# A new order of each engine's work in a turn of an attention and routed feed-forward kernel

## The chip, the cores and the metric

The kernel runs on one core of one Trainium2 chip. The metric is the device time of one execution in microseconds (us). Engines are named as in the profile: PE (TensorE), DVE (VectorE), ACT (ScalarE), POOL (GpSimd) and SP (SyncE, which here only issues DMAs).

## The reference

```python
# x, ctx: (64, 64, 128); 16 heads of 8
q = layernorm(x) @ Wq.T + bq
k, v = ctx @ Wk.T + bk, ctx @ Wv.T + bv
x = x + softmax(q k^T / sqrt(8)) v @ Wo.T + bo      # in each of 64 sequences; |i-j| <= 64 masks nothing
h = layernorm(layernorm(x)) * gamma + beta
w1, w2 = ternary(w1), ternary(w2)                    # rounded to -1, 0, 1 times a mean
shared = silu(h @ sw1.T) @ sw2.T
probs = softmax(h @ router_w.T)                      # 8 experts; the best one is taken
x = x + shared + max(probs) * (silu(h @ ew1[best].T) @ ew2[best].T)
```

## The kernel before

The 4096 tokens are 16 chunks of 256, each of two tiles of 128 tokens (tile T = 2c and 2c+1 for chunk c, two sequences in a tile). The program has two phases. The first runs 18 turns (`chunks`), in which the chunks are in a software pipeline: turn c projects chunk c+3, does the attention of chunk c, its output product one turn later, and the routing of chunk c-2, whose rows go by an indirect DMA into a table in HBM sorted by expert (`rows_by_expert`). The second phase (20 steps) loads rows in pairs of tiles and does the shared and the routed layers. Every engine has a program of its own, written out by hand as a `body(c, r, k)` of calls, executed strictly in order. Engines meet only by semaphores. So the order of calls in each `body` is the schedule.

What matters for the change is the way of the terms of q and k. Products of q and k are made from high and low fp16 parts that have to be laid out over partitions in another way, and this is done through HBM:

- ACT writes the high parts of chunk c+3 (`q_hi` L857, `k_hi` L861), DVE the low parts (`q_lo` L1040, `k_lo` L1045).
- SP stores them to `qk_dram` with 8 DMAs (`store_terms`, L365). It waits until the load of chunk c+1, which read the same half of `qk_dram`, has landed (`terms_loaded`).
- SP loads the terms of a chunk back with 5 DMAs, one for `q_t` (L372) and four for `k_t` (L374). `load_terms` waits until the stores of this chunk have landed, and until PE has done the last products with the chunk that used the same half of `k_t`, two chunks before (`st_done`).

The body of SP in turn c is store_terms(c+3), then load_terms(c+2).

PE makes the scores of a tile twice: `scores_a` (L574, four products into each of the two banks A[0] and A[1]), from which DVE takes row maxima (`maxima` L1052); the maxima are turned on PE (`turn_negmax`, which first issues three idle products in `keep_awake`, L582), copied by ACT (`keep_negmaxT` L875), and then `scores_st` makes the transposed scores with the maxima taken off (L599 and L603, into the banks ST[0] and ST[1]). ACT takes exponentials of each bank (L881), PE multiplies them with v (`attend` L615), DVE divides (L1064).

The lines of PE in a turn, in their order before: scores_st of tile 2c (both halves), scores_a of 2c+1 (both), attend 2c-1, proj_v c+1 (L560), turn_x c+3 (L542), turn_negmax 2c+1, proj_q c+3 (L547), turn_n2 c-2 (L639), scores_st 2c+1 (both), proj_k c+3 (L552), route c-2 (L646), attend 2c, scores_a 2c+2 (both; it waits for the terms of chunk c+1), turn_attn c-1 (L625), turn_negmax 2c+2, proj_o c-1 (L632), count c-2 (L656 to L660).

Some banks are shared by steps that have nothing else to do with each other: M1 by proj_k, proj_v, turn_n2 and turn_attn, so proj_k of chunk c+3 waits until ACT has read turn_n2's result (`keep_hT`, L889).

The second normalise (of the chunk's rows after attention) runs as: DVE variance, POOL power -1/2 (L487) and product (L489), then ACT (`normalise2`, L895). The counting of tokens by expert is DVE's: `seen` (L1156, L1163), token numbers (L1140, L1144), bases (L1150).

Of the kernel before, what the change touches and what calls it, by code (L numbers as in the profile page):

```python
# [33 lines left out]
ALU = mybir.AluOpType  # L34
# [7 lines left out]
P = 128  # L42
# [17 lines left out]
def block_program(nc, x_in, ctx_in, wts_in, ffn_in, out):  # L60
# [14 lines left out]
    with ExitStack() as stack:  # L75
# [59 lines left out]
        negmean2 = sb("negmean2", [P, 2])  # L135
        nmr2 = sb("nmr2", [P, 2])
# [6 lines left out]
        onehot = sb("onehot", [P, 2, EXPERTS])  # L143
# [5 lines left out]
        pos8 = sb("pos8", [P, 2, EXPERTS])  # L149
        pos8m = sb("pos8m", [P, 2, EXPERTS])  # L150
        dest = sb("dest", [P, 2, 2], I32)
        token_no = sb("token_no", [P, 2])
# [83 lines left out]
        qk_hi_done = sem("qk_hi_done")  # L236
        qk_lo_done = sem("qk_lo_done")
        v_done = sem("v_done")
        a_done = sem("a_done")
        max_done = sem("max_done")  # L240
        negmax_turned = sem("negmax_turned")
        negmaxT_ready = sem("negmaxT_ready")
        st_done = sem("st_done")
        e_done = sem("e_done")
# [26 lines left out]
        gate_chain = sem("gate_chain")  # L271
        place_chain = sem("place_chain")
# [63 lines left out]
        def _(sp):  # L336
# [20 lines left out]
            def store_terms(c, r, used):  # L357
                if used:
                    sp.wait_ge(terms_loaded[r], twos(c, r, -2) * 5)
                for qk in range(2):  # L360
                    sp.wait_ge(qk_lo_done, c * 2 + 1 + qk)
# [31 lines left out]
            def body(c, r, k):  # L393
# [34 lines left out]
        def _(pool):  # L428
            n = [0]

            def then(ins):
# [26 lines left out]
                     (token_no[:, :], [[TILE, 2]], 0, 1),  # L458
# [23 lines left out]
            def scale2(c, k):  # L482
# [5 lines left out]
                pool.wait_ge(rstd2_done, c * 2 + 1)  # L488
                nc.gpsimd.tensor_tensor(nmr2[:, :], negmean2[:, :], rstd2[:, :], ALU.mult).then_inc(rstd2_done, 1)  # L489

            def scatter(c, r, k):
# [4 lines left out]
                pool.wait_ge(row_done, c + 1)  # L496
                carry_waits(pool)
# [4 lines left out]
            def body(c, r, k):  # L502
# [5 lines left out]
                if has(k + 4):  # L508
                    x_scale(c + 4, r, k + 4)
                if has(k - 1):  # L510
                    scale2(c - 1, k - 1)
                if has(k - 2):
                    scatter(c - 2, r, k - 2)
# [19 lines left out]
        def _(pe):  # L533
# [30 lines left out]
            def scores_a(T, r, i, k):  # L564

                if i == 0:
                    pe.wait_ge(terms_loaded[r], k)
                for hh in range(2):
                    if T is not None:
                        pe.wait_ge(max_done, T * 2 - 1 + hh)  # L570
                    for b in range(2):
                        for q in (2 * hh, 2 * hh + 1):
                            t0 = i * TILE + b * S
                            last = mm(A[hh][b * S:(b + 1) * S, (q % 2) * 256:(q % 2 + 1) * 256],  # L574
                                      q_t[:, r, q, t0:t0 + S], k_t[:, r, q, 2 * i + b].rearrange("p m s -> p (m s)"), start=True, stop=True,
                                      skip_group_check=True)
                    last.then_inc(a_done, 1)
# [6 lines left out]
            def turn_negmax(T, i, before_it):  # L584
                before_it()
                keep_awake(3)
                pe.wait_ge(max_done, T * 2 + 2)
                tr(M2[:, :].bitcast(BF16)[:, 0:P], negmax[:, i, :], identb[:, :]).then_inc(negmax_turned, 1)

            def scores_st(T, r, i, k):  # L590

                pe.wait_ge(negmaxT_ready, T + 1)
                for hh in range(2):
                    if k >= 1:
                        pe.wait_ge(e_done, T * 2 - 1 + hh)
                    for pr in range(4):
                        pair = 4 * hh + pr
                        q, m = pair // 2, (pair % 2) * 2
                        mm(ST[hh][:, pr * 128:(pr + 1) * 128], sel[:, pair].rearrange("p a b -> p (a b)"), negmaxT[:, i, :],  # L599
# [795 lines left out]
```

## Time and profile before

| | us |
|---|---|
| median of 3 runs | 350.81 (349.71 to 353.36) |
| profiled execution, its own time | 352.5 |
| span of the profiled execution | 350.6 |
| PE busy in the span | 262.4 (75%) |
| DVE, ACT, POOL busy | 193.4, 181.4, 123.3 |
| granted PE clock, mean | 0.919 |

Times in the rows are from the span's start. What the profile calls the chain is followed back from the last instruction through whatever released each wait. "SPq" is the issuing of DMAs by SP. Line numbers are those of the kernel before.

### The profile page before, as it was taken

The page shows a single profiled execution, that of the slowest core. Times are in us where ns is not written, and L with a number is a line of the kernel's source. Part 1 is how long each engine was busy: PE and PEld are TensorE (multiplying, and loading weights), DVE is VectorE, ACT ScalarE, POOL GpSimd, SP SyncE. Part 2 cuts the span into 40 slices and gives each one's busy share as a digit, 9 for nine tenths or more (in the row PEclk, how much of TensorE's full clock was granted, in tenths as well). Part 3 has the DMA queues.
Part 4 walks back from the last instruction along what each step waited for, and adds up shares of the span by engine and source line. Part 5 has one row for each costly group of instructions (what it writes and reads, how often), then busy time and mean ns, then how long its engine had stood idle before and what let it go on. Part 6 is the DMA issues. An engine that isn't in the chain of part 4 may idle for free.

```text
span 350.6 us, 10604 instructions
## 1 busy us (share of the span) xinstructions
PE 262.4 (75%) x3493; PEld 220.4 (63%) x3494; DVE 193.4 (55%) x857; ACT 181.4 (52%) x449; POOL 123.3 (35%) x176
## 2 busy tenths in 40 slices
PE   1585887576998988898989878968206979799860
PEld 0383765365776777676867766757104969698860
DVE  4433366466667556866676556655871545455540
ACT  1435265263675557665766654572005767567730
POOL 7810011020452245234523342344200356546562
PEclk9999999898998999999999998996755899899995
DMA  7144665653553355335534562001013334324210
GB/s 238 37 103 139 177 221 165 174 173 74 127 134 94 91 123 150 94 99 121 141 94 103 128 166 39 32 31 33 30 52 101 89 109 119 108 82 118 78 38 0
DMA packets 64496, 37.05 MB, mean 106 GB/s; under 512 B 36782, under 2 KB 59570, under 8 KB 64192
## 3 DMA queue, kind: packets, MB, share of 16 engines
q1 hardware_dynamic: 61632, 30.07, 32.9%
q0 software_dynamic: 2816, 6.37, 5.2%
q8 instruction: 27, 0.44, 0.5%
q14 instruction: 21, 0.17, 0.1%
HBM read 20.60 MB, written 16.33 MB: 105 GB/s over the span
## 4 chain that ended last, share of the span: by engine, by line
PE 31%; SPq 27%; DMA 16%; DVE 9%; issue 8%; ACT 4%; POOL 3%; POOLq 0%; DVEq 0%; ACTq 0%
SPq L365 14%; DMA k_t<-qk_terms 14%; PE bank L801 9%; SPq L374 9%; PE bank L782 3%; PE bank L787 3%; PE bank L667 2%; PE bank L669 2%; SPq L372 2%; PE bank L547 1%; PE bank L672 1%; PE bank L615 1%; PE bank L773 1%; DVE negmax L1052 1%; SPq L391 1%
## 5 line engine op out<-in xcount | busy, mean ns | idle before, releaser
L524 POOL DMA_INDIRECT out<-o_rows,o_idx x40 | 39.3, 983 | 50.2 <-DVE o_idx L1348 42.2
L1052 DVE TENSOR_REDUCE negmax<-bank 128x8 bf16<-128x512 f32 x64 | 42.1, 684 | 18.3 <-PE bank L574 18.3
L487 POOL TENSOR_TENSOR rstd<-w2var,minus_half 128x2 f32<-128x2 f32 x16 | 11.2, 698 | 108.4 <-DVE w2var L1094 108.4
L881 ACT ACTIVATE e_t<-bank,lne 128x512 f32<-128x512 f32 x64 | 41.8, 684 | 7.7 <-PE bank L603 7.5
L801 PE MATMUL bank<-t,g 128*128 128x128 f32 (+1 forms) x320 | 42.0, 287 | 0.0
L801 PEld LDWEIGHTS bank<-t,g 128*128 128x128 f32 x320 | 39.4, 201 | 0.0
L615 PE MATMUL bank<-v_t,e_t 128*64 128x18 f32 x1024 | 35.5, 212 | 5.0 <-DVE attn L1064 4.6
L499 POOL DMA_INDIRECT rows_by_expert<-rows,dest x32 | 32.0, 1001 | 20.1 <-issue 13.9
L615 PEld LDWEIGHTS bank<-v_t,e_t 128*64 128x64 f32 x1024 | 33.0, 138 | 8.6 <-issue 5.1
L599 PE MATMUL bank<-negmaxT,sel 128*128 128x128 bf16 x256 | 33.5, 222 | 0.9 <-ACT negmaxT L875 0.8
L603 PE MATMUL bank<-q_t,k_t 128*128 128x64 f16 x512 | 33.5, 195 | 0.0
L603 PEld LDWEIGHTS bank<-q_t,k_t 128*128 128x128 f16 x512 | 31.4, 99 | 0.4
L574 PE MATMUL bank<-k_t,q_t 128*64 128x256 f16 x256 | 20.6, 283 | 12.4 <-DMA k_t<-qk_terms 12.4
L1338 DVE SCALAR_TENSOR_TENSOR o_part<-bank,in_rows 128x128 f32<-128x128 f32 x40 | 12.2, 346 | 31.9 <-PE bank L801 25.1
L599 PEld LDWEIGHTS bank<-negmaxT,sel 128*128 128x128 bf16 x256 | 25.3, 99 | 1.7 <-ACT negmaxT L875 0.8
L963 ACT ACTIVATE h<-bank,wts 128x256 f32<-128x256 f32 x20 | 11.3, 564 | 28.9 <-PE bank L773 28.5
L470 POOL TENSOR_TENSOR rstd<-veps,minus_half 128x2 f32<-128x2 f32 x16 | 11.4, 714 | 38.3 <-DVE veps L1031 38.2
L885 ACT ACTIVATE attnT<-bank 128x256 f32<-128x256 f32 x16 | 6.1, 384 | 34.3 <-PE bank L625 34.3
L1040 DVE SCALAR_TENSOR_TENSOR qk_hl<-bank,wts,qk_hl 128x256 f16<-128x256 f32 x16 | 7.7, 484 | 28.1 <-ACT qk_hl L857 28.1
L976 ACT ACTIVATE g<-bank,s 128x128 f32<-128x128 f32 x80 | 22.9, 382 | 0.2
L582 PE MATMUL bank<-sel,identb 128*128 128x384 bf16 x96 | 22.9, 352 | 0.0
L895 ACT ACTIVATE rows<-rows,nmr,rstd 128x128 f32<-128x128 f32 x32 | 14.1, 486 | 16.0 <-POOL nmr L489 16.0
(166 smaller groups left out, 618.8 us busy)
## 6 DMA issues: line engine op xcount, KB each, us to landing
qk_terms<-qk_hl SPq DMA_DIRECT2D x128, 64.0 KB
in_rows<-rows_by_expert SPq DMA_DIRECT2D x40, 130.0 KB
q_t<-qk_terms SPq DMA_DIRECT2D x16, 256.0 KB, 3.1
k_t<-qk_terms SPq DMA_DIRECT2D x64, 64.0 KB, 3.5
w_in<-in_ffn SPq DMA_DIRECT2D x3, 768.0 KB, 5.3
rows_by_expert<-zeros SPq DMA_DIRECT2D x8, 130.0 KB, 2.4
x_all<-in_x SPq DMA_DIRECT2D x1, 1024.0 KB, 6.1
c_t<-in_ctx SPq DMA_DIRECT2D x1, 1024.0 KB, 8.8
```

The lines of the kernel that those rows point to most:

```text
L365: sp.dma_start(qk_dram[r, qk, :, t], qk_hl[:, r, qk, part, :]).then_inc(terms_stored[r], 16)
L374: sp.dma_start(k_t[32 * m:32 * m + 32, r, :, :, m, :].rearrange("p q b s -> p (q b) s"), qk_dram[r, 1, m].rearrange("t (d q) (b s) -> (t d ...
L499: nc.gpsimd.indirect_dma_start(by_expert, bass.IndirectOffsetOnAxis(ap=dest[:, r, i:i + 1], axis=0), rows[:, r, i, :], None).then_inc(scat ...
L524: nc.gpsimd.indirect_dma_start(out, bass.IndirectOffsetOnAxis(ap=o_idx[:, r, i:i + 1], axis=0), o_rows[:, r, i, :], None, bounds_check=TOK ...
L582: mm(M2[:, 128:512], identb[:, :], sel[:].rearrange("p a b c -> p (a b c)")[:, 0:384], start=True, stop=True)
L599: mm(ST[hh][:, pr * 128:(pr + 1) * 128], sel[:, pair].rearrange("p a b -> p (a b)"), negmaxT[:, i, :], start=True, stop=False, skip_group_ ...
L603: last = mm(ST[hh][:, pr * 128 + b * S:pr * 128 + (b + 1) * S], k_t[:, r, q, 2 * i + b, m:m + 2, :].rearrange("p m s -> p (m s)"), q_t[:, ...
L615: last = mm(AV[64 * b:64 * b + 64, pair * 2 * VW:(pair + 1) * 2 * VW], e_t[:, i, pair // 4, pair % 4, b, :], v_t[:, r, 2 * i + b, pair].re ...
L801: last = mm(o, g32[:, r, w, c, i * TILE:(i + 1) * TILE], wt, start=(c == 0), stop=(c == 1))
L881: fn(e_t[:, i, hh].rearrange("p a b c -> p (a b c)"), ST[hh][:, :], ACT.Exp, bias=lne_col, scale=SCALE).then_inc(e_done, 1)
L976: last = fn(g32[:, r, 1, c, i * TILE:(i + 1) * TILE], F1[r][1][:, c * CH + i * TILE:c * CH + (i + 1) * TILE], ACT.Silu, scale=s1[:, bass.d ...
L1052: v.tensor_reduce(negmax[:, i, 8 * hh:8 * hh + 8], A[hh][:, :].rearrange("p (a b) -> p a b", b=S), X, ALU.max, negate=True).then_inc(max_d ...
```

## The change

- In every `body` the calls stand in another order. scores_a and scores_st are now called for one half (bank) at a time, and each half has its own semaphores (`a_done`, `max_done`, `st_done`, `e_done`), as have q and k (`q_lo_done`, `k_lo_done`).
- SP calls load_terms(c+2) ahead of store_terms(c+3).
- normalise2 is on DVE, as subtract and multiply; `negmean2` and the product `nmr2` on POOL are gone.
- The two additions of `seen` are on POOL (`add_seen`), the token numbers are a POOL iota into the rows (`number_tokens`), `seen` starts with the base of each expert's region, so `place_base` is gone, and the one-hot is written once, in bf16.
- `keep_awake` issues two products for each wait where it issued three.

```diff
@@ SP
             def load_terms(c, r, used):
                 sp.wait_ge(terms_stored[r], twos(c, r, 0) * 8)
                 carry_waits(sp)
                 if used:
-                    sp.wait_ge(st_done, (c - 1) * 4)
+                    for hh in range(2):
+                        sp.wait_ge(st_done[hh], (c - 1) * 2)
...
+                if has(k + 2):
+                    load_terms(c + 2, r, True)
                 if has(k + 3):
                     store_terms(c + 3, 1 - r, True)
-                if has(k + 2):
-                    load_terms(c + 2, r, True)
@@ PE, body
                 if has(k):
-                    scores_st(c * 2, r, 0, k)
-                    scores_a(c * 2 + 1, r, 1, None)
-                if has(k - 1):
-                    attend(c * 2 - 1, 1 - r, 1, k - 1 + 1)
+                    scores_a(c * 2 + 1, r, 1, 0, None)
                 if has(k + 1):
                     proj_v(c + 1, ...)
+                if has(k - 1):
+                    attend(c * 2 - 1, 1 - r, 1)
+                if has(k):
+                    scores_a(c * 2 + 1, r, 1, 1, None)
+                    scores_st(c * 2, r, 0, 1)
+                    scores_st(c * 2, r, 0, 0)
+                    turn_negmax(c * 2 + 1, 1, ...)
+                if has(k + 1):
+                    scores_a(c * 2 + 2, 1 - r, 0, 1, twos(c, r, 1) * 5)
                 if has(k + 3):
                     turn_x(c + 3, 1 - r, k + 3)
-                if has(k):
-                    turn_negmax(c * 2 + 1, 1, ...)
-                if has(k + 3):
-                    proj_q(c + 3, 1 - r)
                 if has(k - 2):
                     turn_n2(c - 2, r, ...)
-                if has(k):
-                    scores_st(c * 2 + 1, r, 1, k + 1)
                 if has(k + 3):
                     proj_k(c + 3, k + 3, ...)
+                    proj_q(c + 3, 1 - r)
+                if has(k):
+                    scores_st(c * 2 + 1, r, 1, 1)
+                if has(k + 1):
+                    scores_a(c * 2 + 2, 1 - r, 0, 0, None)
                 if has(k - 2):
                     route(c - 2, ...)
-                if has(k):
-                    attend(c * 2, r, 0, k)
-                if has(k + 1):
-                    scores_a(c * 2 + 2, 1 - r, 0, twos(c, r, 1) * 5)
                 if has(k - 1):
                     turn_attn(c - 1, 1 - r, ...)
+                if has(k):
+                    attend(c * 2, r, 0)
                 if has(k + 1):
                     turn_negmax(c * 2 + 2, 0, ...)
                 if has(k - 1):
                     proj_o(c - 1, ...)
+                if has(k):
+                    scores_st(c * 2 + 1, r, 1, 0)
                 if has(k - 2):
                     count(c - 2, k, ...)
@@ ACT, body (as it is now)
+                keep_v(c + 1), exponentials(c * 2, half 1), keep_xT(c + 3), keep_negmaxT(c * 2 + 1),
+                exponentials(c * 2, half 0), keep_hT(c - 2), k_hi(c + 3), q_hi(c + 3), keep_attnT(c - 1),
+                keep_negmaxT(c * 2 + 2), expo, normalise(c + 4), exponentials(c * 2 + 1, half 1, then 0)
@@ POOL
-                pool.wait_ge(rstd2_done, c * 2 + 1)
-                nc.gpsimd.tensor_tensor(nmr2[:, :], negmean2[:, :], rstd2[:, :], ALU.mult).then_inc(rstd2_done, 1)
+            def add_seen(c, k):
+                pool.wait_ge(onehot_done, c + 1)
...
+                nc.gpsimd.tensor_tensor(seen2[:, :], seen[:, :], onehot_b[:, 0, :], ALU.add).then_inc(seen_chain, 1)
...
+                nc.gpsimd.tensor_tensor(seen[:, :], seen2[:, :], onehot_b[:, 1, :], ALU.add).then_inc(seen_done, 1)
@@ DVE
+            def normalise2(c, r):
+                dve.wait_ge(rstd2_done, c + 1)
+                for i in range(2):
+                    v.tensor_scalar(rows[:, r, i, 0:D], rows[:, r, i, D:2 * D], mv2[:, i, 0:1], rstd2[:, i:i + 1],
+                                    ALU.subtract, ALU.mult).then_inc(n2_done, 1)
```

(The two sections of SP and PE are word for word but for the waits behind "..."; that of ACT names its calls in their new order.)

What stands in each engine's program, in one turn of the steady part. First SP's queue, before: the stores of chunk c+3 and behind them the load of chunk c+2.

```order
L365 DMA qk_terms<-qk_hl 4x32x256 [waits terms_loaded0,qk_lo_done]
L365 DMA qk_terms<-qk_hl 4x32x256 x3
L365 DMA qk_terms<-qk_hl 4x32x256 [waits qk_lo_done]
L365 DMA qk_terms<-qk_hl 4x32x256 x3
L372 DMA q_t<-qk_terms 128x1024 [waits terms_stored1,st_done]
L374 DMA k_t<-qk_terms 32x16x64 x4
```

SP's queue now, the same turn.

```order
L370 DMA q_t<-qk_terms 128x1024 [waits terms_stored1,st_done1,st_done0]
L372 DMA k_t<-qk_terms 32x16x64 x4
L362 DMA qk_terms<-qk_hl 4x32x256 [waits terms_loaded0,q_lo_done]
L362 DMA qk_terms<-qk_hl 4x32x256 x3
L362 DMA qk_terms<-qk_hl 4x32x256 [waits k_lo_done]
L362 DMA qk_terms<-qk_hl 4x32x256 x3
```

The load (`q_t`, `k_t`) moved ahead of the eight stores of the same turn. Its two waits are the same as before, now as two semaphores for `st_done`.

PE before, where it first uses a new chunk's terms (`terms_loaded`): late in the turn, behind proj_k, route (the 128x8 products) and attend.

```order
L552 MATMUL bank<-c_t,wts 128x256 [waits hT_ready,c_loaded3]
L646 MATMUL bank<-wts,hT 128x8 [waits negmaxT_ready,hT_ready]
L646 MATMUL bank<-wts,hT 128x8
L615 MATMUL bank<-v_t,e_t 64x18 [waits attn_done,e_done]
L615 MATMUL bank<-v_t,e_t 64x18 x15
L574 MATMUL bank<-k_t,q_t 64x256 [waits max_done,terms_loaded0]
L574 MATMUL bank<-k_t,q_t 64x256 x3
L574 MATMUL bank<-k_t,q_t 64x256 [waits max_done]
L574 MATMUL bank<-k_t,q_t 64x256 x3
L625 MATMUL bank<-ident,attn 128x128 [waits attn_done,qk_lo_done]
```

PE now at that place: the first half of scores_a of tile 2c+2 stands right behind turn_negmax of tile 2c+1.

```order
L600 MATMUL bank<-sel,identb 128x384 [waits dest_done]
L600 MATMUL bank<-sel,identb 128x384
L607 MATMUL bank<-identb,negmax 128x128 [waits max_done1,max_done0]
L592 MATMUL bank<-k_t,q_t 64x256 [waits max_done1,terms_loaded1]
L592 MATMUL bank<-k_t,q_t 64x256 x3
L561 MATMUL bank<-ident,xn 128x128 [waits x2_done,xn_ready]
L561 MATMUL bank<-ident,xn 128x128
L659 MATMUL bank<-ident,rows 128x128 [waits v_done,n2_done]
L659 MATMUL bank<-ident,rows 128x128
L571 MATMUL bank<-c_t,wts 128x256 [waits hT_ready,c_loaded3]
L566 MATMUL bank<-xT,wts 128x256 [waits xT_ready]
```

The wait for `terms_loaded` moved ahead of turn_x (`ident,xn`), turn_n2 (`ident,rows`), proj_k (`c_t,wts`) and proj_q (`xT,wts`). Between turn_n2 and proj_k, where both halves of scores_st of tile 2c+1 stood (L599, L603), there is nothing now. The second half of scores_st of tile 2c+1 went to the end of the turn, behind proj_o; it is the last that uses the chunk's `k_t`.

ACT before, from the exponentials of tile 2c on.

```order
L881 ACTIVATE e_t<-bank,lne 128x512 [waits av_done,st_done] x2
L895 ACTIVATE rows<-rows,nmr,rstd 128x128 [waits rstd2_done]
L895 ACTIVATE rows<-rows,nmr,rstd 128x128
L869 ACTIVATE v_t<-bank 64x32x8 [waits av_done,v_proj]
L869 ACTIVATE v_t<-bank 64x32x8
L840 ACTIVATE xT<-bank 128x256 [waits q_proj,x_turned]
L875 ACTIVATE negmaxT<-bank 128x128 [waits st_done,negmax_turned]
L857 ACTIVATE qk_hl<-bank,wts 128x256 [waits terms_stored1,q_proj]
L889 ACTIVATE hT<-bank,wts 128x256 [waits n2_turned]
```

ACT now, from the copy of v on.

```order
L898 ACTIVATE v_t<-bank 64x32x8 [waits av_done,v_proj]
L898 ACTIVATE v_t<-bank 64x32x8
L911 ACTIVATE e_t<-bank,lne 128x512 [waits av_done,st_done1]
L867 ACTIVATE xT<-bank 128x256 [waits q_proj,x_turned]
L905 ACTIVATE negmaxT<-bank 128x128 [waits st_done1,st_done0,negmax_turned]
L911 ACTIVATE e_t<-bank,lne 128x512 [waits av_done,st_done0]
L919 ACTIVATE hT<-bank,wts 128x256 [waits n2_turned]
L890 ACTIVATE qk_hl<-bank,wts 128x256 [waits terms_stored1,k_proj]
```

The normalise (`rows`) is gone from ACT. One exponential (`e_t`, of bank ST[0]) now stands behind the copy of `xT`, which needs turn_x, and ahead of `hT`.

## Rows read from the trace of the kernel before

**Rows 1.** The page, its part 4: the chain by line.

```profile
SPq L365 14%; DMA k_t<-qk_terms 14%; PE bank L801 9%; SPq L374 9%; PE bank L782 3%; PE bank L787 3%; PE bank L667 2%; PE bank L669 2%; SPq L372 2%; PE bank L547 1%; PE bank L672 1%; PE bank L615 1%; PE bank L773 1%; DVE negmax L1052 1%; SPq
```

**Rows 2.** Timeline of SP's queue: start, us, line, DMAs.

```profile
48.18 10.63 SPq L365 DMA_DIRECT2D qk_terms<-qk_hl  x8
...
63.67 4.31 SPq L391 DMA_DIRECT2D rows_by_expert<-zeros  x8
...
75.81 0.59 SPq L372 DMA_DIRECT2D q_t<-qk_terms  x1
...
81.72 4.67 SPq L365 DMA_DIRECT2D qk_terms<-qk_hl  x8
...
98.01 0.42 SPq L372 DMA_DIRECT2D q_t<-qk_terms  x1
```

**Rows 3.** The chain in order of time: start, us, what.

```profile
78.42 3.22 DMA k_t<-qk_terms
...
100.57 5.17 DMA k_t<-qk_terms
...
206.65 4.55 DMA k_t<-qk_terms
...
223.69 0.57 PE bank L632 x4
```

**Rows 4.** Timeline of one steady turn, PE's rows: start, us, line.

```profile
160.26 0.70 PE L547 MATMUL bank<-xT,wts 128*128 128x256 f32 x2 [0.57 <-ACT xT L840]
...
160.80 0.38 PE L639 MATMUL bank<-ident,rows 128*128 128x128 f32 x2
...
162.07 0.67 PE L552 MATMUL bank<-c_t,wts 128*128 128x256 f32 x2
...
162.58 0.51 PE L646 MATMUL bank<-wts,hT 128*128 128x8 f32 x4
...
163.02 1.11 PE L615 MATMUL bank<-v_t,e_t 128*64 128x18 f32 x32
...
164.61 0.63 PE L574 MATMUL bank<-k_t,q_t 128*64 128x256 f16 x8 [0.48 <-DMA k_t<-qk_terms]
...
165.17 0.44 PE L625 MATMUL bank<-ident,attn 128*128 128x128 f32 x2
...
165.44 0.65 PE L582 MATMUL bank<-sel,identb 128*128 128x384 bf16 x3
...
166.60 0.68 PE L632 MATMUL bank<-wts,attnT 128*128 128x128 f32 x4
...
169.89 0.69 PE L560 MATMUL bank<-wts,c_t 128*64 128x64 f32 x16
```

**Rows 5.** Timeline of the same turn, ACT's rows.

```profile
159.82 0.38 ACT L840 ACTIVATE xT<-bank 128x256 f32<-128x256 f32 x1
...
160.10 0.27 ACT L875 ACTIVATE negmaxT<-bank 128x128 bf16<-128x128 bf16 x1
...
161.37 0.56 ACT L889 ACTIVATE hT<-bank,wts 128x256 f32<-128x256 f32 x1
...
167.97 1.26 ACT L881 ACTIVATE e_t<-bank,lne 128x512 f32<-128x512 f32 x2 [0.16 <-PE bank L603]
```

**Rows 6.** Windows of 0.5 us about a wait: busy of PE, PEld, DVE, ACT, POOL; PEclk; DMA.

```profile
209.00:209.50 0.50, 0.00 (x0) 0.00 (x0) 0.00 (x0) 0.00 (x0) 0.00 (x0) 1.00 0.64 117
212.50:213.00 0.50, 0.50 (x3) 0.06 (x1) 0.50 (x1) 0.32 (x2) 0.00 (x0) 0.50 0.67 104
...
215.50:216.00 0.50, 0.50 (x14) 0.45 (x13) 0.50 (x6) 0.50 (x1) 0.00 (x0) 1.00 0.00 0
```

**Rows 7.** Groups of instructions by form: busy us, mean ns, idle before.

```profile
L1064 DVE TENSOR_TENSOR attn<-bank,rden 128x128 f32<-128x128 f32 x32 | 9.3, 291 | 1.6
...
L489 POOL TENSOR_TENSOR nmr<-negmean,rstd 128x2 f32<-128x2 f32 x16 | 3.1, 196 | 1.3
```

**Rows 8.** Timeline of PE, the first scores_st of turn 0.

```profile
42.78 0.22 PE L599 MATMUL bank<-negmaxT,sel 128*128 128x128 bf16 x1 [0.46 <-ACT negmaxT L875]
```

More of the change, by code:

```diff
@@ L509, in body @@
                     x_scale(c + 4, r, k + 4)
+                if has(k - 2):
+                    add_seen(c - 2, k - 2)
                 if has(k - 1):
@@ L562, in proj_v, with scores_a @@
                 last.then_inc(v_proj, 1)
-            def scores_a(T, r, i, k):
-                if i == 0:
+            def scores_a(T, r, i, hh, k):
+                if k is not None:
                     pe.wait_ge(terms_loaded[r], k)
[L568 to L577, printed above, removed]
+                if T >= 1:
+                    pe.wait_ge(max_done[hh], T)
+                for b in range(2):
+                    for q in (2 * hh, 2 * hh + 1):
+                        t0 = i * TILE + b * S
+                        last = mm(A[hh][b * S:(b + 1) * S, (q % 2) * 256:(q % 2 + 1) * 256],
+                                  q_t[:, r, q, t0:t0 + S], k_t[:, r, q, 2 * i + b].rearrange("p m s -> p (m s)"), start=True, stop=True,
+                                  skip_group_check=True)
+                last.then_inc(a_done[hh], 1)
             def keep_awake(times):
@@ L585, in turn_negmax, with scores_st @@
                 before_it()
-                keep_awake(3)
-                pe.wait_ge(max_done, T * 2 + 2)
+                keep_awake(2)
+                for hh in range(2):
+                    pe.wait_ge(max_done[hh], T + 1)
                 tr(M2[:, :].bitcast(BF16)[:, 0:P], negmax[:, i, :], identb[:, :]).then_inc(negmax_turned, 1)
-            def scores_st(T, r, i, k):
+            def scores_st(T, r, i, hh):
                 pe.wait_ge(negmaxT_ready, T + 1)
-                for hh in range(2):
[L594 to L599, printed above, removed]
-                           start=True, stop=False, skip_group_check=True)
-                        for b in range(2):
-                            t0 = i * TILE + b * S
-                            last = mm(ST[hh][:, pr * 128 + b * S:pr * 128 + (b + 1) * S],
-                                      k_t[:, r, q, 2 * i + b, m:m + 2, :].rearrange("p m s -> p (m s)"), q_t[:, r, q, t0:t0 + S],
-                                      start=False, stop=True, skip_group_check=True)
-                    last.then_inc(st_done, 1)
@@ L608, in attend @@
-            def attend(T, r, i, k):
-                pe.wait_ge(e_done, T * 2 + 2)
-                if k >= 1:
+                if T >= 1:
+                    pe.wait_ge(e_done[hh], T)
+                for pr in range(4):
+                    pair = 4 * hh + pr
+                    q, m = pair // 2, (pair % 2) * 2
+                    mm(ST[hh][:, pr * 128:(pr + 1) * 128], sel[:, pair].rearrange("p a b -> p (a b)"), negmaxT[:, i, :],
+                       start=True, stop=False, skip_group_check=True)
+                    for b in range(2):
+                        t0 = i * TILE + b * S
+                        last = mm(ST[hh][:, pr * 128 + b * S:pr * 128 + (b + 1) * S],
+                                  k_t[:, r, q, 2 * i + b, m:m + 2, :].rearrange("p m s -> p (m s)"), q_t[:, r, q, t0:t0 + S],
+                                  start=False, stop=True, skip_group_check=True)
@@ L612, in attend @@
+                last.then_inc(st_done[hh], 1)
+            def attend(T, r, i):
+                for hh in range(2):
+                    pe.wait_ge(e_done[hh], T + 1)
+                pe.wait_ge(v_done, T // 2 * 2 + 2)
+                if T >= 1:
                     pe.wait_ge(attn_done, T)
@@ L889, in keep_hT @@
                 fn(hT32[:, :], M1[:, 0:CH], ACT.Identity, bias=ln_col[:, 1:2], scale=ln_col[:, 0:1]).then_inc(hT_ready, 1)
-            def normalise2(c, r):
-                act.wait_ge(rstd2_done, (c + 1) * 2)
-                for i in range(2):
-                    fn(rows[:, r, i, 0:D], rows[:, r, i, D:2 * D], ACT.Identity, bias=nmr2[:, i:i + 1],
-                       scale=rstd2[:, i:i + 1]).then_inc(n2_done, 1)
             lne_col = lne[:, 0:1]
@@ L1228, in body @@
                 if has(k + 4):
+                    x_moments(c + 4, r, k + 4)
                     x_aggregate(c + 4, r, k + 4)
-                if has(k + 4):
                     x_eps(c + 4, r)
+                if has(k - 2):
+                    normalise2(c - 2, r)
                 if has(k - 1):
```

215 lines of the change are left out of this document (102 added, 113 removed).

## The prediction

> **What bounds the kernel now.** I read the page first, its chain by line, then the queue of SP, then the chain in order of time, and last one steady turn engine by engine. The chain by line is the surprise: PE is the busiest engine, but the first phase's share of the chain is SP's issuing (L365, L374, L372: 14, 9 and 2%) and the landing of k_t (14%) [rows 1]. In order of time that is one loop that feeds itself: the load of k_t lands, SP issues the eight stores that waited for it (4.67 us), then the load (0.42 to 0.59 us for q_t, four k_t DMAs), and the load has to land again [rows 2, 3]. k_t lands at 78.42 + 3.22 = 81.64 and at 206.65 + 4.55 = 211.20; eleven turns lie between, so a turn takes 11.78 us. From the first issue of a load to its landing it is 81.64 - 75.81 = 5.83 us at the shortest of twelve and 105.74 - 98.01 = 7.73 at the longest [rows 2, 3]; I take 6.9. PE has slack of about 1 us in a turn, so a better order of PE alone would bring little, and breaking SP's loop is the right thing to want.
>
> **SP: the load ahead of the stores.** The load no longer waits for stores issued in the same turn, so the loop above is gone (stores are issued behind a load; they wait only for the load of the turn before). What is late next? load_terms(c+2) has a second wait: `st_done` of chunk c, both tiles and both halves, because it overwrites the k_t that they read. Before, the last of these products stood in the middle of PE's turn c, and the terms were used late in turn c+1: most of a turn for a load of 7 us. Now the last half of scores_st of tile 2c+1 is at the end of turn c, and the first use of the next terms is the first half of scores_a right behind turn_negmax, early in the next turn. That makes a new loop: last scores_st, load, first scores_a, rest of PE's turn, last scores_st.
>
> **The cover of the load.** Between the last scores_st and the gated scores_a, PE has: count (0.12, an estimate), scores_a, two halves, 0.56 (its eight products from 164.61 to 165.17), proj_v 0.63 to 0.69, attend 1.05 to 1.11, scores_st of two halves 1.06 (an estimate: 162.07 - 160.80 = 1.27 with turn_n2, which is some 0.21 of it), and turn_negmax with two fillers 0.42 (0.65 for three less one) [rows 4]. The sum is 3.85 us. The load needs 6.9. PE stands still for some 3 us in each turn.
>
> **The rest of the loop.** From the gated scores_a on, per turn: scores_a half 0.28; turn_x, which ends at 0.72 (0.44 long, as the two 128x128 transposes of L625). Then ACT. Its exponential of ST[0] and its hT stand behind xT in the program, and xT needs turn_x, so all of them start only now: xT from 0.77, negmaxT 0.28 later, the exponential 0.22 later, hT 0.60 later, done 0.56 after that: 2.43 [rows 5] (0.28 is 160.10 - 159.82, an exponential is half of 1.26). proj_k waits for hT since both use bank M1; before, both halves of scores_st stood between turn_n2 and proj_k and covered that. Now PE idles from about 1.0 to 2.5. Then proj_k 0.51 (162.07 to 162.58), proj_q 0.54, scores_st half 0.53, scores_a half 0.28, route 0.44, turn_attn 0.27, attend 1.05, turn_negmax 0.42, proj_o 0.59 to 0.68, scores_st half 0.53, and 0.2 until the last product is out [rows 4]: 2.5 + 5.3 = 7.85 us. With SP's reaction (0.15), the load (6.9) and the start of PE (0.05) the loop is **14.9 us** against 11.78.
>
> **The clock.** Where PE stood still from about 209 to 211.2, the granted clock was still 1.00 in the idle time, was 0.50 at 212.5 and 1.00 again at 215.5, so some 3.4 us at the lower of the two levels (1.2 instead of 2.4 GHz) [rows 6]. With an idle time of 3 us in each turn I expect the same in most turns. Of 3.4 to 5 us at half clock part lies in the wait for hT; of the rest half is lost. Between 0 and 2.2 us a turn are possible; I take 1.0. **The turn is then 15.9 us.**
>
> **Sum.** Turn 0 starts its scores_st at 42.78 [rows 8]. It has no route, no turn_n2, no proj_o yet; I estimate its end at 50.2. The load of chunk 2 goes out then, not at 58.8 behind the stores (48.18, 10.63 us long, slowed by 2 MB of bulk loads that are in the queue there) [rows 2], and lands at about 59. Turn 1 ends 5.5 us later; the stores, the eight clears of 4.31 us [rows 2] and a load of weights are issued by then, and the load of chunk 3 goes out at about 65 and lands at 73, where it landed at 81.64. So the change is ahead by 8.6 us at first. Then eleven full turns (2 to 12) of 15.9: 73 + 174.9 = 247.9. Turn 13 projects nothing (no turn_x, proj_k, proj_q, and no wait for hT): its loop is 4.8 + 0.2 + 6.9 = 12.0, with the clock 13.0. Turn 14 goes on for 4.9, with the clock 5.3. Turn 14 ends at 266.2; before, its proj_o ended at 223.69 + 0.57 = 224.3 [rows 3]. The loss is 41.9 us. Turns 15 to 17 and the second phase I leave as they are. The profiled execution (352.5 us, its span 350.6) would take 394.4; on the median of the runs shown, 1.7 us lower, it is 350.8 + 41.9 = 392.7.
>
> **The other edits.** normalise2 on DVE: two instructions on 128x128 from SBUF, not shown in this trace; the nearest row is the divide of the same size, 291 ns [rows 7], so 0.3 to 0.6 us a turn on DVE, which waits for the terms anyway: 0. Should it not hide, it is at most 16 x 0.6 = 10 us more; in the last two turns, where the chain runs through it, it takes the place of POOL's product (0.2 [rows 7]) and ACT's pair, a gain of up to 1.5 us, not counted. Counting: two additions and an iota come to POOL, 0.15 to 0.2 us each by the 196 ns of a small product [rows 7]. Behind them on POOL wait the power of the second normalise and the scatter. The second addition waits for count, the power waits for the variance, which DVE has 0.5 us later: 0, and if late at most 0.4 us a turn. DVE loses seven small instructions, PE two fillers a turn (they are in the sum). The half-wise semaphores add waits of no length.
>
> **A rule on the load.** The whole case hangs on the load's 5.8 to 7.7 us [rows 2, 3]. The Trainium skill ("DMA: Bandwidth & Descriptors", Anatomy of one DMA) gives one DMA of the software-issued kind about 2.0 us plus bytes at 436 GB/s; for 512 KB that is an estimate of 3.2 us, and by it the load would hide under the cover, which is the first rival below. The same page says that transfers want at least 512 B apiece for line rate; these of k_t are runs of 64 fp16 values. The trace sides against 3.2 us: no load of the twelve took under 5.83.
>
> **Rivals.**
> 1. The load is hidden: it was slow only for the stores issued just ahead of it, and returns within the cover of 3.85 us. For it: before, each load stands directly behind eight stores in the same queue. Against it: the four k_t issues alone go on till 2.6 to 3 us, and the last still took 3.22 us to land at its best [rows 3]. The turn would be 3.85 + 7.65 = 11.5; 73 + 126.5 + 8.6 + 4.9 = 213.0, 11.3 us ahead of 224.3: **339.5 us**, faster. It decides from a load shorter than about 4.5 us. Chance 0.06.
> 2. Shortest loads and no wait for hT (ACT gets ahead of the terms): loop 5.9 + 0.2 + 6.0 = 12.1; 73 + 133.1 + 10.8 + 4.9 = 221.8: **348.3 us**, no difference or a hair faster. Chance 0.05.
> 3. The loop as in my sum, but the clock holds: 73 + 163.9 + 12.0 + 4.9 = 253.8, a loss of 29.5: **380.3 us**. For it: shorter waits in the trace did not lower the clock. Chance 0.27.
> 4. The clock stays low for most of what follows the wait: 17.1 a turn, 73 + 188.1 + 14 + 5.5 = 280.6, a loss of 56.3: **407 us**. Chance 0.10.
>
> **How the numbers follow.** My forecast has 0.52. It is 392.7 us. Its own range: loads of 6.2 to 7.4 us and a clock term of 0.5 to 1.6 give -12 and +11. The range reaches over rival 3 (at a shorter load, 6.2, it is 372) and over rival 4: 370 to 410. Faster by over 1% holds rival 1 and some of rival 2: 0.08; within 1% (which is about what a measurement of this kernel can tell): 0.04; slower by over 1%: 0.88.
>
> **What would show it.** Right: the chain of the first phase runs scores_st, SPq, k_t landing, scores_a; L592 waits for k_t about 3 us in nearly every turn (some 35 to 45 us in all, 12 before); k_t lands every 15 to 16 us; PE waits a second time, some 1.5 us, at L571 for hT; PEclk has low stretches in the turns. Wrong: landings 11 to 12 us apart; a load from first issue to landing under 5 us; SP's chain still with the stores (L362) in it; no wait at L571. If the landings lie 14.9 apart at full clock, the loop was right and only the clock term wrong.

## The result and the profile after

The changed kernel takes 398.59 us (median of 10 runs, 390.72 to 405.42), the kernel before 351.61 us beside it (10 runs, 349.59 to 353.71): 47.0 us more by the medians. The ratio counts only runs within 1.5% of the fastest of their kernel and is 1.12, with a 95% interval of 1.1128 to 1.1271, which is some 42 us. The profiled execution took 410.6 us (span 408.8), 12 us over the median: its granted clock, 0.782 on the mean, was among the lowest of its runs, so it has probably more of the low clock than a middling run.

The page first: the clock in 40 slices, and the chain by line.

```profile
PEclk9995976785857599958577685875886578999996
...
DMA k_t<-qk_terms 10%; PE bank L828 8%; SPq L372 8%; PE bank L635 6%; SPq L362 5%; DMA qk_terms<-qk_hl 4%; PE bank L592 3%; PE bank L652 3%; PE bank L571 3%; PE bank L621 3%; PE bank L617 3%; PE bank L666 3%; PE bank L809 3%; PE bank L566 2%; PE bank L600 2%
```

Where the stores (L365) had 14% and the first phase had hardly a line of PE [rows 1], the chain now goes through the load (k_t, SPq L372) and then through PE's own lines in small shares: a whole turn of PE is in the loop. The clock has low slices all through the first phase. The waits of PE in the whole span name the two places (us in total, times, longest):

```profile
PE bank L592 <- DMA k_t<-qk_terms: 31.2, 13, 5.6
...
PE bank L571 <- ACT hT L919: 15.8, 11, 1.6
```

L592 is scores_a, L571 is proj_k. Two of the 13 waits for k_t, of 5.6 and 5.5 us, stand at the two ends of the phase (at 59 and 275); the ten between 80 and 260 are 19.5 us, 1.95 each. SP's queue gives the turns (start, us, line, DMAs); the eight stores now follow each load, as at 142.78:

```profile
69.81 0.32 SPq L370 DMA_DIRECT2D q_t<-qk_terms  x1
...
121.38 0.33 SPq L370 DMA_DIRECT2D q_t<-qk_terms  x1
...
139.68 0.33 SPq L370 DMA_DIRECT2D q_t<-qk_terms  x1
140.05 2.60 SPq L372 DMA_DIRECT2D k_t<-qk_terms  x4
142.78 5.67 SPq L362 DMA_DIRECT2D qk_terms<-qk_hl  x8
152.31 0.33 SPq L370 DMA_DIRECT2D q_t<-qk_terms  x1
...
165.53 0.33 SPq L370 DMA_DIRECT2D q_t<-qk_terms  x1
...
255.90 0.33 SPq L370 DMA_DIRECT2D q_t<-qk_terms  x1
```

Eleven turns from 69.81 to 255.90 are 16.92 us each. Two of them, from 139.68 to 165.53, took 12.63 and 13.22; the other nine 17.80 on the mean. The chain in order of time shows the loop in the first of those two (start, us, what):

```profile
139.55 0.12 PE bank L621 x2
...
139.68 0.33 SPq L370
...
142.03 2.45 DMA k_t<-qk_terms
...
144.52 0.41 PE bank L592 x4
...
145.89 0.38 ACT e_t L911
...
146.34 0.59 ACT hT L919
...
147.07 0.67 PE bank L571 x2
...
152.21 0.07 PE bank L621 x2
...
152.31 0.33 SPq L370
```

It reads as predicted: last scores_st (L621), load, gated scores_a (L592), ACT's chain up to hT, proj_k (L571), the rest of the turn, last scores_st. The load took 144.48 - 139.68 = 4.80 us, the rest 152.28 - 144.52 = 7.76. And the clock (PE's rows of windows: us, busy, PEclk, DMA share, GB/s):

```profile
128.00:128.50 0.50, 0.50 (x4) 0.51 0.25 65
...
140.00:140.50 0.50, 0.50 (x12) 0.50 0.00 0
142.00:142.50 0.50, 0.50 (x18) 1.00 0.88 137
```

Ahead of it PE had stood 2.64 us for k_t; ahead of the short turn it stood 0.53 (PE's timeline, start, us, in brackets the idle time before):

```profile
127.51 0.41 PE L592 MATMUL bank<-k_t,q_t 128*64 128x256 f16 x4 [2.64 <-DMA k_t<-qk_terms]
...
144.52 0.30 PE L592 MATMUL bank<-k_t,q_t 128*64 128x256 f16 x2 [0.53 <-DMA k_t<-qk_terms]
```

From 128 the clock was at the lower of its two levels (1.2 GHz) till about 141.7, 13.6 us, where it was 3.4 us in the kernel before [rows 6]. The stretch from gated scores_a to last scores_st, 127.51 to 139.67, took 12.16 us instead of 7.76. The Trainium skill ("TensorE: Matmul & The Clock Gate", HAM oscillation — how this bites in real kernels) describes this pattern: a wait for a DMA in each tile of a loop makes the next tile start at the low clock. The trace agrees in eight of ten turns: after waits for k_t of 1.44 to 2.90 us the clock went low for some 10 us (five times) or 13.6 us (three times). It doesn't in the two turns from 139.68 to 165.53, whose waits, 0.53 and 1.31 us, were the shortest. The length of the wait does not tell that of the low stretch: 2.90 us was followed by 10 us, 1.95 by 13.6 once and by 10 once.

### The profile page after: what moved, and what is told of

It reads as the page before. It is cut to its first block, busy times and chain, and to the rows that moved or that the text cites. A ratio compares the mean times of both kernels' runs of the same rounds, so it can differ in the third digit from the quotient of the medians.

```text
span 408.8 us, 10630 instructions
## 1 busy us (share of the span) xinstructions
PE 298.0 (73%) x3461; PEld 246.7 (60%) x3462; DVE 207.5 (51%) x776; ACT 169.1 (41%) x417; POOL 129.0 (32%) x208
## 4 chain that ended last, share of the span: by engine, by line
PE 48%; SPq 15%; DMA 15%; issue 6%; ACT 6%; DVE 5%; POOL 3%; POOLq 0%; ACTq 0%; DVEq 0%
DMA k_t<-qk_terms 10%; PE bank L828 8%; SPq L372 8%; PE bank L635 6%; SPq L362 5%; DMA qk_terms<-qk_hl 4%; PE bank L592 3%; PE bank L652 3%; PE bank L571 3%; PE bank L621 3%; PE bank L617 3%; PE bank L666 3%; PE bank L809 3%; PE bank L566 2%; PE bank L600 2%
## 5 line engine op out<-in xcount | busy, mean ns | idle before, releaser
L592 PE MATMUL bank<-k_t,q_t 128*64 128x256 f16 x256 | 31.1, 331 | 31.2 <-DMA k_t<-qk_terms 31.2
L635 PE MATMUL bank<-v_t,e_t 128*64 128x18 f32 x1024 | 45.0, 235 | 4.0 <-DVE attn L1082 2.2
L635 PEld LDWEIGHTS bank<-v_t,e_t 128*64 128x64 f32 x1024 | 42.3, 172 | 8.9 <-issue 6.3
L617 PE MATMUL bank<-negmaxT,sel 128*128 128x128 bf16 x256 | 44.1, 251 | 0.1
L621 PE MATMUL bank<-q_t,k_t 128*128 128x64 f16 x512 | 43.9, 215 | 0.0
L621 PEld LDWEIGHTS bank<-q_t,k_t 128*128 128x128 f16 x512 | 41.0, 115 | 3.8 <-issue 2.5
L592 PEld LDWEIGHTS bank<-k_t,q_t 128*64 128x64 f16 x256 | 10.7, 122 | 37.2 <-DMA k_t<-qk_terms 34.8
L571 PE MATMUL bank<-c_t,wts 128*128 128x256 f32 x32 | 16.1, 598 | 22.2 <-ACT hT L919 15.8
L1337 DVE SCALAR_TENSOR_TENSOR o_part<-bank,in_rows 128x128 f32<-128x128 f32 x40 | 12.3, 347 | 31.6 <-PE bank L828 21.2
L905 ACT ACTIVATE negmaxT<-bank 128x128 bf16<-128x128 bf16 x32 | 8.8, 275 | 37.9 <-PE bank L607 37.8
L898 ACT ACTIVATE v_t<-bank 64x256 f32<-64x256 f32 x32 | 12.8, 399 | 28.0 <-PE bank L635 23.1
L982 ACT ACTIVATE h<-bank,wts 128x256 f32<-128x256 f32 x20 | 11.3, 564 | 29.2 <-PE bank L800 28.8
```

Source lines behind the costliest of these rows:

```text
L571: mm(M1[:, 0:CH], wT[:, 1, :], c_t[:, c], start=True, stop=True).then_inc(k_proj, 1)
L621: last = mm(ST[hh][:, pr * 128 + b * S:pr * 128 + (b + 1) * S], k_t[:, r, q, 2 * i + b, m:m + 2, :].rearrange("p m s -> p (m s)"), q_t[:, ...
L635: last = mm(AV[64 * b:64 * b + 64, pair * 2 * VW:(pair + 1) * 2 * VW], e_t[:, i, pair // 4, pair % 4, b, :], v_t[:, r, 2 * i + b, pair].re ...
```

## Experiments

All edits are to the changed kernel, unless the kernel before is named. Where a time stands beside another, that is the kernel before, measured with it. The changed kernel was not measured again beside them: gains over it are differences of medians to its 398.59 us.

**e1: only SP's order, in the kernel before.**

```diff
+                if has(k + 2):
+                    load_terms(c + 2, r, True)
                 if has(k + 3):
                     store_terms(c + 3, 1 - r, True)
-                if has(k + 2):
-                    load_terms(c + 2, r, True)
```

> The kernel before, with only SP's two calls swapped (load_terms(c+2) ahead of store_terms(c+3)); PE's order is that of before, so the last scores_st is in mid-turn and the new terms are used late. Theory A, as the prediction put it (SP's loop is simply gone, PE is next with 10.1 us of work in a turn): turns of 10.3 to 10.8 us, 335 to 340 us in all. Theory B: the load now stands directly behind the stores of its own chunk and waits for them to land (4.3 us of it at the longest in the changed kernel), so SP has a loop of the same length, load 3.0 + stores 4.7 + landing 3.5 to 4.3 = 11.2 to 12.0: 345 to 353 us, no difference.

354.19 us (353.32 to 357.21) beside 353.28; ratio 1.0075 [1.0034, 1.0117]. Its chain, in order of time (the load and its stores stand between):

```profile
136.42 4.26 DMA qk_terms<-qk_hl
...
140.76 0.33 SPq L372
...
147.95 4.28 DMA qk_terms<-qk_hl
...
152.31 0.33 SPq L372
```

SP's loop is not gone, it has another shape: the load needs the stores of the turn before to have landed in DRAM (4.3 us), the next stores stand behind the load's issue. 11.55 us a turn against 11.78: issue of the load 3.1, of eight stores 4.1, landing 4.3. Theory B held. So SP's order alone brings nothing and costs under 1%, 0.3 to 1.2% by the interval.

**e2: the gated scores_a late** (PE uses the new terms behind proj_q and the first half of scores_st, though still ahead of route and attend; DVE's maxima behind k_lo).

```diff
-                    scores_a(c * 2 + 2, 1 - r, 0, 1, twos(c, r, 1) * 5)
...
+                    scores_a(c * 2 + 2, 1 - r, 0, 1, twos(c, r, 1) * 5)
                     scores_a(c * 2 + 2, 1 - r, 0, 0, None)
```

> The changed kernel, but the first half of scores_a of tile 2c+2 (the one that waits for the terms) stands behind the first half of scores_st of tile 2c+1, next to the other half; on DVE its maxima stand behind k_lo. Theory (the loop last scores_st, load, first scores_a): the load of 5 to 6 us gets a cover of some 7.5 us, the wait of PE for k_t all but goes and the clock holds: turns of 11.5 to 12 us, 340 to 355 us. Rival (the new order costs time by itself, by the wait for hT or on DVE): the wait moves elsewhere and the time stays above 375 us.

373.68 us (365.78 to 376.08) beside 353.28, too spread for a ratio. It brings half of the loss back and misses the expected time by about 20 us; the quickest of its four runs misses it too. Waits of PE, 60 to 270:

```profile
PE bank L659 <- DVE rows L1116: 12.5, 11, 2.1
PE bank L571 <- ACT hT L918: 9.0, 11, 1.5
PE bank L592 <- DMA k_t<-qk_terms: 6.3, 3, 4.2
```

**e3: a third buffer for k_t and q_t**, so that the load of chunk c+2 waits for the scores_st of a turn earlier.

```diff
-        k_t = sb("k_t", [P, 2, QUADS, NB, 4, S], F16)
+        k_t = sb("k_t", [P, 3, QUADS, NB, 4, S], F16)
...
-                        sp.wait_ge(st_done[hh], (c - 1) * 2)
+                        if c >= 3:
+                            sp.wait_ge(st_done[hh], (c - 2) * 2)
```

(q_t likewise; all uses take index c % 3, and the third buffer is zeroed like the others.)

> The changed kernel in its own order, but q_t and k_t have three buffers, so a load waits for the scores_st of the chunk before last, done a turn earlier. Theory (the reuse of the buffer is what ties the load to the last scores_st): PE's wait at the gated scores_a goes, the time falls to what SP's queue or the wait for hT allow, turns of 11.5 to 12.5 us, 340 to 362 us. Rival (the early place of scores_a is bad whatever the buffers, since the stores land too late for any load): less than a third of the loss comes back, above 380 us.

356.63 us (352.77 to 362.28) beside 353.28; ratio 1.0047 [1.0, 1.0093]. This one wait held nearly the whole loss, 42 of 47 us by the medians; by the ratios 12% came down to 0.5%. The order of all engines is that of the changed kernel. PE waits for k_t once between 60 and 270, for 0.3 us. SP's rows, and PE's largest wait in the phase now:

```profile
151.65 0.32 SPq L372 DMA_DIRECT2D q_t<-qk_terms  x1
...
155.13 4.60 SPq L362 DMA_DIRECT2D qk_terms<-qk_hl  x8
163.33 0.33 SPq L372 DMA_DIRECT2D q_t<-qk_terms  x1
```

```profile
PE bank L574 <- ACT hT L922: 10.2, 11, 1.5
```

A turn of 11.68 us, and the load goes out 163.33 - 159.73 = 3.6 us behind the last store: now the loop of e1 sets the turn. PE's wait for hT is still there, 10.2 us, and seems to be hidden in that loop for the most part, since the time is near that of the kernel before.

**e4: more fillers**, 12 instead of 2 behind one turn_negmax, to bridge the wait with work on PE.

```diff
-                keep_awake(2)
+                keep_awake(12 if i == 1 else 2)
```

> The changed kernel with ten more idle products (12 for 2) in turn_negmax of tile 2c+1, right ahead of PE's wait for the terms; nothing else moves. At full clock they are 1.6 us inside a wait of 1.6 to 2.4 us. Theory (a third of the loss is the low clock that follows the standstill): the granted clock rises from 0.78 to 0.9 in the changed kernel to above 0.93, turns of 12.6 to 13.5 us, 362 to 375 us. Rival (the clock is not decided there, or the fillers lengthen the loop): 395 us or more.

387.67 us (386.47 to 393.15) beside 353.28; ratio 1.0994 [1.0927, 1.1061]. 11 us gained, fewer than expected. PE in three windows:

```profile
70.00:241.00 171.00, 144.87 (x2261) 0.97 0.39 97
176.00:186.00 10.00, 10.00 (x110) 0.50 0.11 31
241.00:290.00 49.00, 32.44 (x325) 0.67 0.10 30
```

From 83.62 to 237.80 there are eleven turns. In ten of them the clock held, and they took 13.0 to 13.9 us, 13.6 on the mean; in one it was low for 10 us, and it took 18.2. Behind 241 the clock fell all the same. So the loop at full clock is some 13.6 us with the fillers in it, and the low clock is a real part of the loss but the smaller one.

**e5: hT early** (turn_n2 ahead of the gated scores_a; on ACT the exponential of ST[0], negmaxT and hT ahead of xT).

```diff
@@ PE
+                if has(k - 2):
+                    turn_n2(c - 2, r, ...)
                 if has(k + 1):
                     scores_a(c * 2 + 2, 1 - r, 0, 1, twos(c, r, 1) * 5)
...
-                if has(k - 2):
-                    turn_n2(c - 2, r, ...)
@@ ACT
                     exponentials(c * 2, 0, 2 * k, 1)
+                if has(k):
+                    exponentials(c * 2, 0, 2 * k, 0)
+                    keep_negmaxT(c * 2 + 1, 1, k)
+                if has(k - 2):
+                    keep_hT(c - 2)
                 if has(k + 3):
                     keep_xT(c + 3, 1 - r, k + 3)
-                if has(k):
-                    keep_negmaxT(c * 2 + 1, 1, k)
-                    exponentials(c * 2, 0, 2 * k, 0)
-                if has(k - 2):
-                    keep_hT(c - 2)
```

> The changed kernel, with turn_n2 on PE ahead of the gated scores_a, and on ACT the exponential of ST[0], the copy of negmaxT and hT ahead of xT. Theory (PE's second wait, for hT at proj_k, is in the loop of the load): the wait of 15.8 us at L571 goes and each turn is 1.5 to 1.9 us shorter at full clock, somewhat more where the clock is low: 368 to 382 us. Rival (PE waits as long for something else, or the wait for the terms grows by what is saved): 392 us or more.

373.91 us (368.76 to 377.6) beside 351.91; ratio 1.0547 [1.0455, 1.064]. The time is as expected, 25 us gained. The wait at L571 is gone, but turn_n2 now waits for normalise2 on DVE. Waits of PE, 60 to 270:

```profile
PE bank L659 <- DVE rows L1117: 14.6, 10, 2.4
PE bank L592 <- DMA k_t<-qk_terms: 12.4, 7, 3.1
```

**e6: the last scores_st early**, so that the load can start earlier.

```diff
                     scores_st(c * 2 + 1, r, 1, 1)
+                    scores_st(c * 2 + 1, r, 1, 0)
...
-                if has(k):
-                    scores_st(c * 2 + 1, r, 1, 0)
```

> The changed kernel, with the last half of scores_st of tile 2c+1 right behind its first half and not at the end of the turn; scores_a is as early as in the changed kernel. Theory (the loop is last scores_st, load, first scores_a): it is now load 5.5 + 0.2 and 4.8 on PE = 10.5 us, so the rest of PE's turn covers the load and turns of 11.5 to 12.2 us come from the queue of SP or the wait for hT: 343 to 358 us. Rival (the early scores_a is what costs, whatever frees k_t): above 380 us.

371.3 us beside 351.91, 27 us gained where 40 to 55 were expected. But that median says little: the four runs took 356.91, 367.81, 374.79 and 375.86 us, at mean granted clocks of 0.909, 0.888, 0.831 and 0.861. They are too spread for a ratio, and the quickest lies within the expected range, 42 us below the changed kernel. Waits of PE in the profiled execution, which is the slowest of the four, 60 to 270:

```profile
PE bank L571 <- ACT hT L918: 10.9, 11, 1.5
PE bank L659 <- DVE rows L1116: 8.7, 8, 1.7
PE bank L592 <- DMA k_t<-qk_terms: 7.6, 2, 4.5
```

The wait for k_t is down to two occurrences. What is left of the loss here in three of four runs, and in e2, would be the other two waits and low-clock stretches; that is argued from the waits, not shown by a run.

**e7: stores first again**, the SP order of before in the changed kernel.

> The changed kernel with SP's old order: store_terms(c+3), then load_terms(c+2). Theory: in the new order of PE the low part of q is ready some 6.2 us after the gated scores_a, and eight stores of 0.55 us behind it end at about 10.8, so the load, free at 8.0, starts some 2.8 us later: turns longer by 2.8 us, 420 to 440 us. That would say that loading first is needed by the new order and not what costs. Rival (loading first is itself a part of the loss): 385 us or less.

450.16 us (448.81 to 454.98) beside 351.91; ratio 1.2828 [1.2737, 1.292]. The direction is as expected, the size beyond it. Two turns of SP, and the landing of the load in each of them:

```profile
154.85 4.73 SPq L362 DMA_DIRECT2D qk_terms<-qk_hl  x8
159.76 0.42 SPq L370 DMA_DIRECT2D q_t<-qk_terms  x1
...
174.68 4.58 SPq L362 DMA_DIRECT2D qk_terms<-qk_hl  x8
179.44 0.36 SPq L370 DMA_DIRECT2D q_t<-qk_terms  x1
```

```profile
162.19 3.89 DMA k_t<-qk_terms
...
181.81 3.80 DMA k_t<-qk_terms
```

The two loops are then one behind the other: the stores' issue is added to the load's path in each turn of 19.7 us. Given PE's new order, the load ahead of the stores is a help, not the fault.

**e8: the other edits, with the order of before on every engine** (what is left of the change: normalise2 on DVE, counting on POOL, half-wise semaphores, two fillers for three).

> The changed kernel with the order of before on PE, ACT, DVE and SP: what is left of the change are normalise2 on DVE, the counting on POOL, two fillers for three and the semaphores by half. Theory (these edits hide, as the prediction counted them, with up to 1.5 us won at the end of the first phase): 348 to 353 us. Rival (part of the loss is theirs, by DVE's longer turn or POOL's waits): 357 us or more.

353.16 us (349.15 to 357.54) beside 351.91; ratio 0.9963 [0.9912, 1.0014]. They cost nothing that can be measured: the interval ends at 0.14% more.

**e9 and e10: q's four stores issued by ACT**, e9 in the kernel before, e10 in e3 with hT early.

```diff
+                for t in range(4):
+                    nc.scalar.dma_start(qk_dram[r, 0, :, t], qk_hl[:, r, 0, t % 2, :]).then_inc(terms_stored[r], 16)
...
+                if has(k + 3):
+                    store_q(c + 3, 1 - r)
```

> The kernel before, but the four stores of q's terms are issued by ACT (from its own queue, late in its turn, ahead of its normalise) from chunk 3 on; SP keeps the four of k's and the loads. Theory (the turn of before is set by SP's queue: landing, eight stores at 0.55 us, load): the loop loses 2.3 us, PE with 10.1 us of work and 0.5 to 1 us of waits is next, turns of 10.5 to 11.2 us, 336 to 346 us, better than both kernels. Rival (the issues cost ACT as much as they save on SP, or ACT's wait for the landing of the load moves the loop to ACT): 350 us or more.

> The changed kernel with three edits at once: third buffer of q_t and k_t, hT ahead of xT (turn_n2 ahead of the gated scores_a), and the stores of q's terms issued by ACT. Theory (with the loops of the load, of hT and of SP's queue gone the new order has nothing left that holds it above PE's 9.8 us of work): turns of 10.3 to 11.2 us, 333 to 346 us. Rival (the order has more waits between the engines than that of before): turns above 11.5 us, 350 us or more.

e9: 375.11 us (371.5 to 377.64) beside 353.36, ratio 1.0627 [1.0554, 1.0699]. e10: 381.18 us (378.17 to 383.48), ratio 1.0796 [1.072, 1.0872]. Both theories failed, and the reason lies with ACT, as its timeline in e9 shows:

```profile
191.91 2.76 ACTq L888 DMA_DIRECT2D qk_terms<-qk_hl  x4
194.78 0.88 ACT L833 ACTIVATE xn<-x_all,nmr,rstd 128x128 f32<-128x128 f32 x2 [2.69 <-issue]
```

Four issues hold ACT's program for 2.76 us, and all that PE needs of it comes later: in e9 PE waits for xT 22.8 us in 15 times (8.4 in 16 in the kernel before), in e10 for e_t 39.1 us in 15 times.

**e11 and e12: the same stores through POOL**, which had slack; e11 in the kernel before, e12 in e3 with hT early.

```diff
+            def store_q(c, r):
...
+                    nc.gpsimd.dma_start(qk_dram[r, 0, :, t], qk_hl[:, r, 0, t % 2, :]).then_inc(q_stored[r], 16)
...
+                if has(k + 3):
+                    store_q(c + 3, 1 - r)
```

> The kernel before, but the four stores of q's terms go from chunk 3 on through POOL's queue, in POOL's turn behind the scale of the first normalise, where POOL idles for about 6 us; SP keeps the stores of k's and the loads. Theory (SP's queue sets the turn; with ACT the issues only moved the load onto an engine with no idle time to give): SP's loop loses 2.3 us, POOL has the room, turns of 10.6 to 11.3 us, 337 to 347 us. Rival (the four issues take POOL 1 us each and hold back the power of the second normalise and the scatter, or the stores land later than SP's did): 352 us or more.

> The changed kernel with the third buffer, hT ahead of xT, and q's stores through POOL's queue, ahead of its counting. Theory: as with the same edit on the kernel before, plus the 9.8 us of work that PE has in the new order: 335 to 347 us. Rival (POOL's stores wait for the low part of q, which comes late in the new order, and the counting, the power and the scatter stand behind them): 360 us or more.

e11: 345.57 us (344.8 to 348.5) beside 351.49, ratio 0.9877 [0.9792, 0.9962]. e12: 344.54 us (341.24 to 346.43), ratio 0.9844 [0.9772, 0.9915]. The times are as expected, and both are faster than both kernels, by 1.2 and 1.6% against the kernel before; the intervals lie below 1, but reach up to 0.4 and 0.9% only. The turns did not get as short as expected (10.6 to 11.3 us). From the load of chunk 3 to that of chunk 14 they are 11.4 us in e11 (71.02 to 196.51) and 11.6 in the kernel before (75.81 to 203.77). So of the 7.3 us that e11 is ahead at chunk 14, 4.8 were won before the load of chunk 3 and 2.5 in the eleven turns. One turn of e12, SP and then POOL:

```profile
148.60 0.33 SPq L381 DMA_DIRECT2D q_t<-qk_terms  x1
...
151.77 3.07 SPq L371 DMA_DIRECT2D qk_terms<-qk_hl  x4
160.28 0.33 SPq L381 DMA_DIRECT2D q_t<-qk_terms  x1
```

```profile
153.65 2.89 POOL L523 DMA_DIRECT2D qk_terms<-qk_hl  x4 [1.42 <-issue]
```

The load follows POOL's last store by 160.28 - 156.54 = 3.7 us, so the landing of the stores still sets this turn of 11.68 us, as long as the one shown of e3; the eleven are 11.8 on the mean, in e3 12.2. The gain over e3 is 12 us by the medians (measured at different times); how much of it is SP's queue and how much hT was not tried apart. e11 and e12 are not told apart by these runs.

## Why the prediction was right, and where it was not

- **The new loop: right, and shown.** A third buffer takes away only the wait of the load for the last scores_st, and 42 of 47 us go with it (e3). The part from gated scores_a to last scores_st was predicted at 7.85 us and measured 7.76 at full clock; the cover was predicted at 3.85, and PE's work from the last scores_st at 121.38 lasted till 127.51 - 2.64 = 124.87, 3.5.
- **The load: over-sized.** The prediction took 6.9 us from the loads of before. Ten loads of the profiled execution (from 86.06 to 237.40) took 4.80 to 7.34, 5.74 on the mean. The argument that was set aside, that loads were slow for the stores ahead of them in the queue, was right in part: loads are 1.2 us shorter now. How much of that is due to the stores is less sure. In e7, with the same order of PE but the stores first again, the two loads shown took 166.08 - 159.76 = 6.32 and 185.61 - 179.44 = 6.17, some 0.5 us over 5.74. With the mean load the loop at full clock is 5.74 + 7.76 + 0.1 = 13.6 us, not 14.9; e4's turns agree.
- **The clock: under-sized.** I took 1.0 us a turn, from one low stretch of 3.4 us [rows 6]. In this execution it is 16.92 - 13.6 = 3.3. The 12 us between this execution and the median, spread over eleven turns, leave about 15.8 a turn in a median run, an estimate, and so a clock term of 2.2, the upper bound that I had set. The two errors have opposite signs: 13.6 + 2.2 against 14.9 + 1.0. That the loss came so near the 41.9 us that were said (47.0 by the medians, 42 by the ratio) is partly this luck. e4 shows the clock's part from below: 11 us come back when it holds for most of the phase, fillers paid.
- **"SP's loop is simply gone": wrong.** e1 shows a loop of the same length through the stores' landing. In the changed kernel it is hidden, since PE's loop is longer; it comes out as soon as that is broken (e3), and it is why the new order in itself brings nothing there.
- **First gain: too large.** The load of chunk 3 was expected to go out at 65 and to land at 73. It went at 69.81; PE, at the low clock there, came to these terms at 75.78 and found them landed. In the kernel before they landed at 81.64 [rows 3], so PE is 5.9 us ahead and not 8.6: the stores and clears next to the bulk loads took 7.51 and 5.43 us. From there, the last full turn's load was issued 52.1 us later than before (255.90 against 203.77).
- **Turns 13 and 14: a little too short; turns 15 to 17 left as they are: right.** From the issue of chunk 14's load to the end of proj_o in turn 14 it is 282.43 - 255.90 = 26.5 us, where 6.9 + 18.3 = 25.2 were foreseen. Here too a shorter load stands against a lower clock, which was 0.57 on the mean from 270 to 280 and 0.58 from 280 to 290. There the loss is 282.43 - 224.24 = 58.2 us, and where the second phase starts it is 322.74 - 263.83 = 58.9, so turns 15 to 17 add 0.7.
- **The wait for hT: right.** 15.8 us in 11 times, 1.4 each, predicted 1.5. Taking it out (e5) let normalise2 on DVE be waited for instead (14.6 us in 10). So the cover that I named for normalise2 at no cost is real only while PE waits for the terms; e8 shows that it costs nothing in the order of before.
- **The wait for k_t: right in kind, smaller in size.** It is 31.2 us in 13 times, against 35 to 45 foreseen; in the steady turns it is 1.95 us each and not some 3. The load is shorter by 1.2 us, which is nearly all of the difference.
- **Other edits at 0: right** (e8, within 1%).
- **Rivals.** The hidden load needed a load under 4.5 us; the shortest of the ten took 4.80. "The clock holds" was nearest in e4's turns, not in the changed kernel.

Open: why the low clock lasted 10 to 13.6 us here and 3.4 us in the kernel before. PE was busy in most of both: for 12.3 of 13.6 us from 128, for the whole 3.4 us at 212 before. One difference is that here PE's second wait, for hT, stands some 2 us behind the first, and that the kernel before has none there; no run separates the two. What is left of the loss in e2, and in three of e6's four runs, is argued only.

## What to carry to other kernels

When a load is moved ahead in its queue, look at its other waits too: here the last reader of the buffer and the first user of the new data were moved together (one later, one earlier), and the cover shrank from most of a turn to 3.5 us. A loop through a double buffer is cheapest to test with a third buffer. A queue's issue time is a resource: four small DMAs held the issuing engine for 2.3 to 3.1 us here, so give them to one that has slack and for which nobody waits.

## What the hardware showed that I had not expected

- A standstill of PE of 2.64 us was followed by 13.6 us at 1.2 GHz, with PE at work in 12.3 of them; standstills of 0.53 and 1.31 us by none. A longer one, 2.90 us, was followed by 10 us only.
- Four DMA issues took ACT 2.76 us (0.69 each), during which none of its computing ran; POOL took 2.89 us (e12) and SP 2.27 us (the kernel before, 105.83 to 108.10) for the same four.
- The landing of small stores in DRAM took 4.26 and 4.28 us behind the last issue in e1, some 3.6 us in e3 and e12, nearly as long as a load of 512 KB from its first issue in the best case (4.80).
